# Six V tiles in three pieces among the first maxima, FFN tile 1 ahead of the spreads, spreads in four shared banks, fewer warm-up matmuls

### What is the reference?

```python
xn = layernorm(x)
Q, K, V = rope(xn @ Wq.T), rope(xn @ Wk.T), xn @ Wv.T      # 32 heads of 8, 8 KV heads
probs = softmax(Q @ K.T / sqrt(8))                          # over 1024 keys, 4 heads share a KV head
attn = (probs @ V) @ Wo.T
shared = (silu(xn @ shared_gate) * (xn @ shared_up)) @ shared_down     # width 256
combine = top-2 of softmax(xn @ router_w), scattered over 8 experts
routed = sum_e combine_e * ((silu(xn @ w_gate_e) * (xn @ w_up_e)) @ w_down_e)   # width 128 each
return x + attn + shared + routed
```

### Which lines change?

FFN tile 1 leaves ORDER and is computed with both halves ahead of the spreads, in bank 4; tile 0 is in bank 6. The V tiles 2 to 7 go into ORDER as W0, W1 and W2, two tiles each, in the COLLECT bank, which K's projection had before them. The spreads of Q and K share banks 0 to 3, Q in the first 256 columns of each and K in the next 256, and K's spread waits for both evictions of Q's. The ring begins at bank 4. The eviction of FFN tile 1 and of Q's spreads come ahead of the rounding of the first weights on ScalarE. The rounding of xnT to x_high moves from ScalarE to GpSimd, and the identity is made by GpSimd and no longer loaded. The warm-up has 14 matmuls in place of 20, and the filler behind the first transposes 5 in place of 6.

```diff
-LOGIT_BANK, Q_BANK, V_BANK, K_BANK = 0, 1, 6, COLLECT
+LOGIT_BANK, Q_BANK, V_BANK, K_BANK = 0, 1, COLLECT, COLLECT
 TURN_BANK = [2, 3, 4, 5]
-Q_SPREAD = [0, 1, 2, 3]
-K_SPREAD = [6, 7, 4, 5]
+SPREAD = [0, 1, 2, 3]
 PLAIN = 2
-PLAIN_BANK = 2
+PLAIN_BANK = [6, 4]
+FIRST = 4
 PSLOTS = 6
...
 TWO_ONES = float(np.array(0x3F803F80, np.uint32).view(np.float32))
-WARM = 20
-FILL = 6
+WARM = 14
+FILL = 5
...
 ORDER = """
-F1 M0 M1 R1 M2 M3 M4 F2 M5 F3 M6 M7 F4 C0 M8 M9 F5 M10 T0 M11 M12 S0 F6 M13 M14 S1 F7 M15 S2 M16 F8 M17 S3
+M0 M1 W0 M2 M3 W1 M4 F2 M5 F3 M6 W2 M7 F4 C0 M8 M9 F5 M10 T0 M11 M12 S0 F6 M13 M14 S1 F7 M15 S2 M16 F8 M17 S3
 M18 V0 V1 V2 M19 S4 M20 F9 M21 S5 M22 V3 T1 S6 M23 V4 S7 M24 V5 S8 M25 V6 S9 M26 V7 T2 S10 M27 V8 S11 M28
...
 """
-KINDS = {"M": "max", "F": "ffn", "R": "rest", "T": "turn", "C": "comb", "S": "score", "V": "values"}
+KINDS = {"M": "max", "F": "ffn", "T": "turn", "C": "comb", "W": "rows", "S": "score", "V": "values"}
 JOBS = [(KINDS[job[0]], int(job[1:])) for job in ORDER.split()] + [("out", t) for t in range(OT)]
-WIDTH = {"max": 2, "score": 2, "values": 0, "turn": 1, "ffn": 1, "rest": 0, "out": 1, "comb": 1}
+WIDTH = {"max": 2, "score": 2, "values": 0, "turn": 1, "ffn": 1, "rows": 0, "out": 1, "comb": 1}
 OWNER, PLACE = [], {}
...
+def ring(place):
+
+    return (place + FIRST) % RING
+
...
-    banks = [(PLACE[job] + n) % RING for n in range(WIDTH[job[0]])]
+    banks = [ring(PLACE[job] + n) for n in range(WIDTH[job[0]])]
     halves = job[0] == "score" and job[1] < HALVES
...
         x_in = [sem(f"x_in{c}") for c in range(CHUNKS)]
-        ident_in, w_qk_in, rot_q_in, rot_k_in, w_vr_in = (
-            sem("ident_in"), sem("w_qk_in"), sem("rot_q_in"), sem("rot_k_in"), sem("w_vr_in"))
+        ones_set, ident_made = sem("ones_set"), sem("ident_made")
+        w_qk_in, rot_q_in, rot_k_in, w_vr_in = (
+            sem("w_qk_in"), sem("rot_q_in"), sem("rot_k_in"), sem("w_vr_in"))
         earlier_in, w_dn_in, w_o_in = sem("earlier_in"), sem("w_dn_in"), sem("w_o_in")
...
             else:
-                for spread, kept in ((Q_SPREAD, (q0_kept, q1_kept)), (K_SPREAD, (k0_kept, k1_kept))):
-                    if place in spread:
-                        eng.wait_ge(kept[spread.index(place) // 2], 1)
+                bank = ring(place)
+                if bank in SPREAD:
+                    eng.wait_ge((q0_kept, q1_kept)[SPREAD.index(bank) // 2], 1)
+                    eng.wait_ge((k0_kept, k1_kept)[SPREAD.index(bank) // 2], 1)
+                if bank in PLAIN_BANK:
+                    eng.wait_ge(gu_kept, PLAIN_BANK.index(bank) + 1)
...
+            pool.memset(ident[:, :], 1.0).then_inc(ones_set, 1)
+            pool.wait_ge(ones_set, 1)
+            pool.affine_select(ident[:, :], ident[:, :], [[-1, P]], ALU.is_equal, 0.0, base=0, channel_multiplier=1
+                               ).then_inc(ident_made, 1)
             pool.memset(v_aug[:, :, :, :], 1.0).then_inc(filled, 1)
...
+            pool.wait_ge(xn_by_vector, CHUNKS + 1)
+            pool.wait_ge(turned_kept, 1)
+            pool.tensor_copy(x_high[:, :, :], xnT[:, :, 0:OWN]).then_inc(x_rounded, 1)
             pool.wait_ge(x_rounded, 1)
-            pool.wait_ge(xn_by_vector, CHUNKS + 1)
             pool.tensor_tensor(x_low[:, :, :], xnT[:, :, 0:OWN], x_high[:, :, :].bitcast(F32), ALU.subtract).then_inc(x_split, 1)
...
-            act.dma_start(ident[:, :], tables[:, 0:P]).then_inc(ident_in, 16)
             act.wait_ge(small_set, 2)
...
             keep_turned(0)
-            act.wait_ge(turned_kept, 1)
-            act.activation(x_high[:, :, :], xnT[:, :, 0:OWN], ACT.Copy).then_inc(x_rounded, 1)
             root(1)
...
             keep_values(LOGIT_BANK, 0, OT, w)
+            act.wait_ge(ident_made, 1)
             act.activation(ident_bf[:, :], ident[:, :], ACT.Copy).then_inc(ident_kept, 1)
...
                 act.wait_ge(comb_turned, 1)
-                act.activation(combT[:, :], pb(PLACE["comb", 0] % RING)[0:EXP * OT, 0:P], ACT.Copy).then_inc(comb_kept, 1)
+                act.activation(combT[:, :], pb(ring(PLACE["comb", 0]))[0:EXP * OT, 0:P], ACT.Copy).then_inc(comb_kept, 1)
...
-                bank = pb(PLAIN_BANK if m == 0 else PLACE["ffn", m] % RING)
+                bank = pb(PLAIN_BANK[m] if m < PLAIN else ring(PLACE["ffn", m]))
                 act.wait_ge(gu_ready, m + 1)
...
-            def keep_spread(spread, bank, to, kept, **scalars):
-                act.wait_ge(spread, 1)
-                act.activation(to, psum[:, bank:bank + 2, 0:CW], ACT.Identity, **scalars).then_inc(kept, 1)
+            def keep_spread(r, bank, to, kept, **scalars):
+                act.wait_ge((q_spread, k_spread)[r], 1)
+                act.activation(to, psum[:, bank:bank + 2, r * CW:(r + 1) * CW], ACT.Identity, **scalars).then_inc(kept, 1)
             keep_gate_up(0)
+            keep_gate_up(1)
+            keep_spread(0, SPREAD[0], q_stack[:, 0, 0, :, :], q0_kept)
+            keep_spread(0, SPREAD[2], q_stack[:, 0, 1, :, :], q1_kept)
             for m in range(PLAIN, PLAIN + 2):
                 round_weights(m)
-            act.wait_ge(vr_ready, 2)
-            keep_values(V_BANK, OT, NT, KV * D)
-            keep_spread(q_spread, Q_SPREAD[0], q_stack[:, 0, 0, :, :], q0_kept)
-            keep_spread(q_spread, Q_SPREAD[2], q_stack[:, 0, 1, :, :], q1_kept)
             act.wait_ge(spread_in, 16)
-            keep_spread(k_spread, K_SPREAD[0], k_stack[:, 0, 0:BLK].rearrange("p (c s) -> p c s", c=2), k0_kept,
+            keep_spread(1, SPREAD[0], k_stack[:, 0, 0:BLK].rearrange("p (c s) -> p c s", c=2), k0_kept,
                         bias=edge[:, 0:1])
...
                     keep_gate_up(n)
-                    if n + 6 in range(PLAIN + 5, FT):
-                        round_weights(n + 6)
+                    if n + 5 in range(PLAIN + 5, FT):
+                        round_weights(n + 5)
+                if kind == "rows" and n == NT // OT - 2:
+                    act.wait_ge(vr_ready, 2)
+                    keep_values(V_BANK, OT, NT, KV * D)
                 if kind == "comb":
...
                 nc.vector.tensor_scalar(k_stack[:, 0, BLK:S].rearrange("p (c s) -> p c s", c=2),
-                                        psum[:, K_SPREAD[2]:K_SPREAD[2] + 2, 0:CW], edge[:, 0:1], None, ALU.add
+                                        psum[:, SPREAD[2]:SPREAD[2] + 2, CW:2 * CW], edge[:, 0:1], None, ALU.add
                                         ).then_inc(k1_kept, 1)
...
                 nc.tensor.matmul(pb(COLLECT)[:, :], warm[:, 0:P], warm[:, :], start=True, stop=True)
-            pe.wait_ge(ident_in, 16)
+            pe.wait_ge(ident_made, 1)
...
                         rows = slice(c * KV * HALF, (c + 1) * KV * HALF)
-                        last = nc.tensor.matmul(pb((Q_SPREAD, K_SPREAD)[r][c])[:, 0:CW], spread_w[rows, r, part, b, :],
+                        last = nc.tensor.matmul(pb(SPREAD[c])[:, r * CW:(r + 1) * CW], spread_w[rows, r, part, b, :],
                                                 parts[rows, r, part, b * CW:(b + 1) * CW],
...
             turn_chunk(3)
-            gate_up_plain(0, PLAIN_BANK, 0)
+            gate_up_plain(0, PLAIN_BANK[0], 0)
             project_k()
-            gate_up_plain(0, PLAIN_BANK, 1)
-            for t in range(OT, NT):
-                values(t)
+            gate_up_plain(0, PLAIN_BANK[0], 1)
+            for w in range(2):
+                gate_up_plain(1, PLAIN_BANK[1], w)
             pe.wait_ge(logits_kept, 1)
...
             pe.wait_ge(qk_read, 2)
-            pe.wait_ge(gu_kept, 1)
             for part in range(3):
                 spread_part(0, part)
-            pe.wait_ge(qk_read, 4)
-            pe.wait_ge(v_kept, 2)
+            pe.wait_ge(q0_kept, 1)
+            pe.wait_ge(q1_kept, 1)
             for part in range(3):
...
                         for n, (wt, xt) in enumerate(((high, x_high), (high, x_low), (low, x_high))):
-                            last = nc.tensor.matmul(pb(PLACE["ffn", m] % RING)[:, w * OWN:(w + 1) * OWN], wt,
+                            last = nc.tensor.matmul(pb(ring(PLACE["ffn", m]))[:, w * OWN:(w + 1) * OWN], wt,
                                                     xt[:, k, :], start=(k == 0 and n == 0),
...
                     turn_rows(n)
-                elif kind == "ffn" and n < PLAIN:
-                    free_bank(pe, ("ffn", n))
-                    gate_up_plain(n, PLACE["ffn", n], 0)
-                elif kind == "rest":
-                    gate_up_plain(n, PLACE["ffn", n], 1)
+                elif kind == "rows":
+                    if n == 0:
+                        pe.wait_ge(qk_read, 4)
+                    for t in range(OT * (n + 1), OT * (n + 2)):
+                        values(t)
                 elif kind == "ffn":
...
```

More of the change, by code:

```diff
@@ L267, in _ @@
                 sp.dma_start(res[:, c * CT:(c + 1) * CT, :], x[c]).then_inc(x_in[c], 16)
-            at = P + EXP * EXP
+            at = EXP * EXP
```

(20 more changed lines are left out.)

### Where does the old version spend its time?

How to read it: one execution, slowest core, us unless ns; L and a number is a source line. 1 busy time by engine, 2 the same in 40 slices (tenths; PEclk the granted TensorE clock), 3 DMA queues, 4 the chain that set the end, 5 groups by cost and what they waited for, 6 DMA issues and landing times.

```text
span 127.5 us, 3001 instructions; the slowest of 8 cores (126.8 to 127.7 us)
## 1 busy us (share of the span) xinstructions
PE 121.1 (95%) x1151; PEld 61.2 (48%) x1151; DVE 103.2 (81%) x154; ACT 94.7 (74%) x185; POOL 68.3 (54%) x106
## 2 busy tenths in 40 slices
PE   5999999899989999999999999999999999999990
PEld 1359787377566554333323232424333233348980
DVE  6498887899998999999899899889889952447171
ACT  4049866945466767999999999999899999990000
POOL 8300369894699499689697194089949120000000
PEclk9999999999999999999999999999999999999999
DMA  2999999630089881010010001012010010012002
GB/s 69 225 290 300 310 344 372 213 90 15 3 267 217 259 292 40 3 41 5 0 41 0 5 0 41 5 41 81 4 46 0 0 46 0 28 43 78 18 3 82
DMA packets 9741, 12.49 MB, mean 98 GB/s; under 512 B 1136, under 2 KB 7040, under 8 KB 9472
## 3 DMA queue, kind: packets, MB, share of 16 engines
q1 hardware_dynamic: 9584, 12.24, 32.0%
q10 hardware_dynamic: 144, 0.07, 0.2%
HBM read 9.41 MB, written 2.89 MB: 97 GB/s over the span
## 4 chain that ended last, share of the span: by engine, by line
PE 79%; DVE 13%; ACT 3%; issue 1%; ACTq 1%
PE psum L949 23%; PE psum L922 14%; DVE unit_max L724 12%; PE psum L896 10%; PE psum L972 6%; PE psum L778 5%; PE psum L934 5%; PE psum L821 3%; PE psum L849 2%; ACT probs L577 2%; PE psum L906 2%; PE psum L808 1%; PE psum L786 1%; PE psum L796 1%; PE psum L840 1%; PE psum L909 1%
## 5 line engine op out<-in xcount | busy, mean ns | idle before, releaser
L724 DVE TENSOR_REDUCE unit_max<-psum 128x2 f32<-128x1024 f32 (+1 forms) x74 | 75.3, 1073 | 4.6 <-PE psum L896 4.1
L577 ACT ACTIVATE probs<-psum 128x512 f32<-128x512 f32 (+1 forms) x119 | 65.6, 641 | 2.3 <-PE psum L922 2.1
L949 PE MATMUL psum<-probs,v_aug 128*32 128x256 f32 x512 | 37.2, 388 | 0.1
L896 PE MATMUL psum<-k_stack,q_stack 51*128 51x512 bf16 x128 | 25.2, 380 | 0.6 <-ACT gu L544 0.6
L922 PE MATMUL psum<-q_stack,k_stack 51*128 51x512 bf16 x128 | 24.6, 384 | 0.5 <-DVE unit_max L724 0.4
L949 PEld LDWEIGHTS psum<-probs,v_aug 128*32 128x32 f32 x512 | 11.9, 108 | 17.2 <-ACT probs L577 6.5
L922 PEld LDWEIGHTS psum<-q_stack,k_stack 51*128 51x128 bf16 x128 | 6.4, 93 | 19.3 <-ACT probs L577 8.5
L417 POOL CAST neg_parts<-neg_max 128x8 bf16<-128x8 f32 x8 | 1.8, 219 | 20.2 <-DVE neg_max L731 20.2
L896 PEld LDWEIGHTS psum<-k_stack,q_stack 51*128 51x128 bf16 x128 | 7.8, 93 | 9.9 <-issue 3.4
L543 ACT ACTIVATE gate<-psum 128x256 f32<-128x256 f32 x10 | 3.8, 384 | 9.4 <-PE psum L934 8.1
L934 PE MATMUL psum<-x_high,w_gu_high 128*128 128x256 f32 x32 | 9.8, 305 | 0.7 <-ACT gu L544 0.6
(11 more groups left out here) (105 smaller groups left out, 148.6 us busy)
## 6 DMA issues: line engine op xcount, KB each, us to landing
gu<-wgu SPq DMA_DIRECT2D x10, 256.0 KB, 8.0
w_dn<-wdn SPq DMA_DIRECT2D x1, 1280.0 KB, 8.2
res<-x SPq DMA_DIRECT2D x4, 256.0 KB, 5.1
xn<-weights_by_expert SPq DMA_DIRECT2D x1, 1024.0 KB, 6.7
heads_out<-heads SPq DMA_DIRECT2D x8, 128.0 KB, 1.9
q_stack<-q_stacks SPq DMA_DIRECT2D x6, 96.0 KB, 4.7
k_stack<-k_stacks SPq DMA_DIRECT2D x12, 48.0 KB, 4.0
spread_all<-spread SPq DMA_DIRECT2D x1, 384.5 KB, 8.8
```

The source lines that it names most:

```text
L577: act.activation(probs[:, i % PSLOTS, part * BLK:(part + n) * BLK], psum[:, bank:bank + n, :].rearrange("p b n -> p (b n)"), ACT.Exp, scal ...
L724: nc.vector.tensor_reduce(unit_max[:, g % 2, a * OT + qt, part:part + n, kh], psum[:, bank:bank + n, :], AX.X, ALU.max).then_inc(max_done, 1)
L896: last = nc.tensor.matmul(pb((PLACE["max", m] + e) % RING), q_stack[rows, p, t, a, qt * P:(qt + 1) * P], k_stack[rows, p, kh * BLK:(kh + 1 ...
L949: last = nc.tensor.matmul(pb(COLLECT)[h * VW:(h + 1) * VW, 0:OWN], v_aug[:, v // 2 * 2 + e, kt, :], probs[:, i % PSLOTS, h * OWN:(h + 1) * ...
```

### How fast was the old version?

| what | value |
|---|---|
| time, median of 3 runs | 129.82 us |
| the profiled execution's own time | 129.63 us |
| its span, slowest core (core 6) | 127.7 us |
| spans of the 8 cores | 126.8 to 127.7 us |
| granted TensorE clock, all cores | 1.000 |
| TensorE matmul busy | 121.1 us (95%) |
| VectorE busy | 103.2 us (81%) |
| ScalarE busy | 94.7 us (74%) |
| GpSimd busy | 68.3 us (54%) |
| first matmul of the maxima, last instruction | 23.25 us, 127.7 us |

### What did the forecast say?

Up to the first maxima, VectorE's work and TensorE's queue bound it; then VectorE's maxima pace a densely filled TensorE. 0.25 us less and 0.15 more gain 0.1, perhaps 0.2 with a bank wait gone: 129.6 us, range 128.4 to 130.7.

### What happened to the run time?

New time over old: 1.0567, so slower.

The changed kernel takes 136.97 us (median of 8 runs, 136.82 to 137.50) where the kernel before takes 129.81 us in the same comparison (one of its 8 runs took 143.69 us, the others 129.38 to 130.03): a ratio of 1.0567, 95% interval 1.0538 to 1.0595, so 7.2 us slower.

The account below looks back on a forecast made before the run.

Parts of the forecast that it names:

- The evictions of Q hold K's spread up by 1.08 us on ScalarE: Shared banks make K's spread wait for both Q evictions, 1.08 us, behind FFN tile 1's eviction, eating most of 0.9 us.
- two weight roundings: On ScalarE, two weight roundings sit ahead of K's eviction and help eat most of the 0.9 us gain.
- VectorE's wait for the root goes, and with the shorter warm-up K's parts come 0.9 us earlier: At the start, six fewer warm-up matmuls and no 1.07 us root wait together bring K and its split 0.9 us.
- The first maxima start about 0.25 us earlier: After the spreads, what remains of the 0.9 us start gain: first maxima about 0.25 us earlier.
- Of 1.56 us more of work on TensorE behind them, 1.4 us disappear in its idle time: After the first maxima start, V adds 2.62 us and tile 1 removes 1.06; about 1.4 us is absorbed, 0.15 lost.
- The 1.67 us of idle from 24 to 45 us: TensorE was busy 19.33 of 21.00 us there; its 1.67 us idle was taken to absorb the added work.
- The ring's new start: No term for it; the ring was named only for a tile 1 bank wait gone, making the gain perhaps 0.2 us.
- The strongest way to the other side was 131.1 us, nothing absorbed: V pieces fall where VectorE needs TensorE's next scores, nothing is absorbed, time 131.1 us; no separate chance given.

### Why was the prediction wrong?

**Main cause.** The kernel is 7.2 us slower, most of all because TensorE now idles 1.24 us between Q's and K's spread and 0.90 us behind K's, and its granted clock then falls to half for 6.8 or 10.2 us on three to six of the eight cores; the time is that of the slowest core. With unused matmuls in the two gaps and nothing else changed, the kernel took 133.03 us in place of 136.97, and no core's mean clock was under 0.997. The first gap comes of the shared banks, in which K's spread waits for Q's evictions. The wait of the second was there before, but filled: before the change, the first half of FFN tile 1 (1.13 us) ran while K's spread was evicted, and it now runs ahead of the spreads. With the warm-up put back to 20 and 6 matmuls and the gaps left open it took 138.03 us, and six cores fell: so it is the idle at the spreads, not the shorter warm-up. Which of the two gaps is needed for the fall was not tried.

**Second cause.** The ring begins at another bank. With the gaps filled, the first bank set so that each job has its old bank gave 130.61 us, 2.4 us less; the kernel before with only its ring turned took 132.73 us against 129.67. A maximum whose banks are neighbours is reduced in one instruction, which frees both banks late; before, the wrap of the ring happened to split ten maxima, nine of them where a later job's second matmul needs just the first bank. With these ten split again in the turned ring, the kernel took 130.20 us; most of the 0.6 us that is left against the kernel before was lost before the first maximum was done.

**What is left**, 0.9 us (130.61 against 129.67, ratio 1.0067), lies between maxima 6 and 8: after the change their distance is 0.95 us longer. The last V piece, 1.10 us of matmuls, stands there, in a stretch in which TensorE had no idle time before: from the first matmul of maximum 6 to that of maximum 8 it took 2.38 us before and 3.41 us after, without a gap in either. No run took this piece alone away, so this rests on the traces.

Point by point:

- *The evictions of Q hold K's spread up by 1.08 us on ScalarE.* Right: TensorE waited 1.24 us for them. (The two weight roundings named beside it cost next to nothing: they ended at 21.98 us, and K's spread at 21.87.) But this wait was priced only as a delay of the first maxima. The step that failed is that idle on TensorE costs just its own length; here 2.14 us of idle, in a stretch in which TensorE had been busy throughout before (10.00 of 10 us, now 7.86), cost 3.9 us more by the clock. The Trainium skill, TensorE: Matmul & The Clock Gate, Part 1, has the clock follow how busy the engine has been recently. The runs agree: the granted clock went to 0.50 behind the two gaps and stayed at 0.997 or more with them filled. Nor does the prediction say that the wait behind K's spread, now 0.90 us of idle, had been filled by half of tile 1.
- *VectorE's wait for the root goes, and with the shorter warm-up K's parts come 0.9 us earlier.* Right in kind, too large: the wait fell from 1.07 to 0.23 us, and K's last part came 0.55 us earlier (21.23 against 21.78). TensorE was through with the warm-up at 6.86 us, but by the chain of waits the projections then waited for their weights, w_qk, which landed at 9.25 us. The shorter warm-up is worth about 1 us: with it put back the changed kernel took 138.03 in place of 136.97 us.
- *The first maxima start about 0.25 us earlier.* Near: the first matmul came at 22.78 us in place of 23.25 on the slowest cores, 0.47 us earlier, and 0.36 us earlier on the median core.
- *Of 1.56 us more of work on TensorE behind them, 1.4 us disappear in its idle time.* Wrong: at whole clock the maxima's lead of 0.66 us at M0 turned into a lag of 0.53 at M8, so 1.19 us were not absorbed, 0.95 of them between M6 and M8, where the last V piece stands. The 1.67 us of idle from 24 to 45 us were a sum over a stretch in which TensorE is now ahead of VectorE, limited by the ring, now behind it; work can't be moved from the one to the other. Taking the first two of the three V pieces out of there gave back 0.25 us only, and TensorE waited 0.76 and 0.74 us for VectorE in their place: these two were absorbed nearly whole. The third cost 0.95 us.
- *The ring's new start* had no term in the sum at all, though the diff turns every bank by three. Behind the first lap of the ring, the jobs wait for the same jobs as before; only which reductions are whole or split changed, and this was worth 2.4 us with the gaps filled. Turning the ring of the kernel before cost 3.1 us, of which 2.5 lie there.
- *The strongest way to the other side was 131.1 us, nothing absorbed.* The measured time is 5.9 us above even that; without the clock and the ring the kernel comes to 130.61 us, which that sentence covers, and for one of the three V pieces, the last, its reason is the right one.

### What carries over to other kernels?

A wait put on TensorE is priced twice: by its own length, and by what the granted clock does after it, so when a change opens a gap in a stretch that was full, look what else TensorE could do there (here unused matmuls of 2 us gave back 3.9 us), and look at the clock of every core, as the time is that of the worst one. In a ring of banks, look at which bank each waiting job really needs: reading two banks in one instruction saves at most 0.14 us here (1.22 us for 1024 columns against twice 0.68) and cost 0.37 to 0.53 us at each of four places where the next maximum's second matmul needed just the first of them. When placement rests on a modulus, a shift by a constant is a change of its own and is to be measured by itself.

### What did the runs show of the hardware?

- The clock fell after TensorE had idled 1.24 and 0.90 us with 0.83 us of matmuls between. It fell at 22.0 to 25.6 us after the start on the six cores, for 6.8 us on three and 10.2 us on three, while two cores with the same two gaps kept it. So the same program takes 130.7 to 130.9 us on a core that kept its clock, 133.9 to 134.1 us on one that had half of it for 6.8 us and 134.7 to 135.2 us on one that had it for 10.2 us, and which cores fall changes from run to run.
- Less idle in one piece went with a shorter fall: with 0.20, 0.76 and 0.74 us of idle between 21 and 26 us the half clock lasted 3.4 us on five cores and cost about 1.4 us (the last maxima 2.14 us behind the kernel before on core 4, 0.77 us on core 6, which kept it).
- In the kernel before, TensorE idles 0.64 us at 25.2 us, and no core falls there.
- The Trainium skill, PSUM — Partial Sum Buffer, section PSUM bank collisions raise a hardware error, says that two engines must keep off the same bank and quadrant even where they touch other columns of it. By this, K's spread into the other half of Q's banks has to wait for Q's evictions; no run here shows what happens without the wait; its price in the changed kernel is the 1.24 us.
